# Graph layer and mixture of experts: token steps with PE and ACT in another order, and the overflow flag read one step later

### Which function is being tuned?

```
# both halves are residual; xn = layernorm(x)
keep    = (adj > 0) & (cumsum(adj > 0, axis=1) <= 64)      # first 64 neighbours of a row
nb_mean = keep @ xn / max(keep.sum(1), 1)
x1      = x + leaky_relu(xn @ W_line.T + b_line) + where(cnt > 0, leaky_relu(nb_mean @ W_nb.T + b_nb), 0)
xf      = layernorm(x1)
probs   = softmax(xf @ gate_w.T + bias)                    # 64 experts
topw, topi = top_k(probs, 8);  topw /= topw.sum() + 1e-8
out     = x1 + (silu(xf @ ws1) * (xf @ ws3)) @ ws2 + sum over the 8 experts of topw * expert(xf)
```

### Which lines change?

The extra-round check for tile i-1 (`find_more`) moves behind the search of tile i, and its last instruction now frees the sign buffer. Extra rows are added into `near` by the gathers themselves, without the buffer `more` and its adds on DVE. The top 8 are found on the raw scores, and one instruction masks the exponentials and sums them. DVE makes only the shift of the second layernorm; ACT scales the row, and ACT also makes the diagonal of 1/count. The three stores of a tile move from ACT's queue to SP's. ACT copies `z` one step later, right behind the sign; PE transposes the normalized row at the start of its step and does the neighbour average and projection at its end. The diff, cut to its core:

```diff
 # sync (SP)
+                if valid(-2):
+                    adj_load(i.back(-2))
+                if valid(-1):
+                    x_load(i.back(-1))
+                if valid(3):
...
+                    sp.dma_start(ranks_d[:, bass.ds(t.n, 1), :].rearrange("e a p -> e (a p)"), ...
+                    sp.dma_start(rows_d[bass.ds(t.n * P, P), :], row[t.slot(4)][:, :])\
...
+                    sp.dma_start(out[bass.ds(t.n * P, P), :], base[:, t.slot(2), :])\
 # gpsimd
+            def gather_more(t):
...
                 for k in range(NBR):
-                    gather(more[:, k, :], idx_more[:, k:k + 1], more_in[k])
+                    gather(near[:, t.slot(2), k, :], idx_more[:, k:k + 1], more_in[k], ALU.add)
+                for k in range(NBR):
+                    pool.wait_ge(more_in[k], 16 * done)
...
             def step(i, valid):
+                if valid(1):
+                    t = i.back(1)
+                    pool.wait_ge(flag_ready, t.n + 1)
+                    some = pool.value_load(flags[0:1, t.slot(2), 0:1], min_val=0, max_val=P)
+                    with pool.If(some > 0):
+                        for k in range(NBR):
+                            pool.wait_ge(near_in[t.slot(2)][k], 16 * (t.round(2) + 1))
+                        gather_more(t)
...
+                    pool.nop().then_inc(near_whole, 1)
                 if valid(0):
                     pool.wait_ge(idx_ready, i.n + 1)
...
 # scalar (ACT): sign(i+1), z(i-2), exp, tanh (i-3), sums_t(i-1), then
-                    act.wait_ge(nbr_ready, i.n - 1)
+                    act.wait_ge(sign_free, i.n - 1)
...
+                if valid(0):
+                    act.wait_ge(inv_done, i.n + 1)
+                    act.activation(mean_diag[:, :], ident[:, :], ACT.Copy, scale=inv_cnt[:, :])\
+                       .then_inc(diag_done, 1)
+                if valid(-1):
+                    zero_near(i.back(-1))
+                if valid(2):
+                    t = i.back(2)
+                    act.wait_ge(shift_done, t.n + 1)
+                    act.activation(row[t.slot(4)][:, 0:D], x1[:, t.slot(4), :], ACT.Identity,
+                                   scale=rstd[:, :], bias=shift[:, :]).then_inc(xf_done, 1)
+                    act.activation(xf_t[:, :, :], ps_xf, ACT.Copy).then_inc(xft_copied, 1)
                 if valid(3):
                     t = i.back(3)
                     act.wait_ge(ht_done, t.n + 1)
...
 # vector (DVE)
             def find_more(t):
+                dve.wait_ge(flag_ready, t.n + 1)
                 apart(dve)
+                some = dve.value_load(flags[0:1, t.slot(2), 0:1], min_val=0, max_val=P)
                 with dve.If(some > 0):
+                    one_more(t)
...
-                dve.tensor_scalar(mean_diag[:, :], ident[:, :], inv_cnt[:, :], None, ALU.mult)\
-                   .then_inc(nbr_ready, 1)
+                dve.nop().then_inc(sign_free, 1)
...
+                link.did(dve.tensor_scalar(neg_max[:, :], mx8[:, 0:1], -1.0, None, ALU.mult))
+                dve.match_replace(struck[:, :], mx8[:, :], ps_scores, STRUCK).then_inc(struck_done, 1)
+                dve.tensor_scalar(mask[:, t.slot(4), :], struck[:, :], 0.99 * STRUCK, None, ALU.is_lt)\
+                   .then_inc(mask_done, 1)
...
-                    r.did(dve.reciprocal(inv_sum[:, :], e_sum[:, :]))
-                    r.did(dve.tensor_scalar(probs[:, :], e_sb[:, :], inv_sum[:, :], None, ALU.mult))
-                    r.did(dve.max(top8[:, :], probs[:, :]))
+                    r.did(dve.scalar_tensor_tensor(out=e_top[:, :], in0=e_sb[:, :], scalar=1.0,
+                                                   in1=mask[:, tr.slot(4), :], op0=ALU.mult, op1=ALU.mult,
+                                                   accum_out=top_sum[:, :]))
...
-                dve.tensor_scalar(row[s4][:, 0:D], x1[:, s4, :], mv[:, 0:1], rstd[:, :],
-                                  ALU.subtract, ALU.mult).then_inc(xf_done, 1)
+                dve.scalar_tensor_tensor(out=shift[:, :], in0=mv[:, 0:1], scalar=-1.0, in1=rstd[:, :],
+                                         op0=ALU.mult, op1=ALU.mult).then_inc(shift_done, 1)
...
             def step(i, valid):
                 if valid(0):
                     find(i)
+                if valid(1):
+                    find_more(i.back(1))
+                if valid(0):
+                    take_inverse(i)
...
 # tensor (PE), order of a step before: sums and projection (i-1), ranks, g transposes, y (i-3),
 #   row transposes and scores (i-2), count_full (i+1), hidden product (i-2)
 # after: row transposes (i-2), ranks and g transposes (i-3), scores (i-2), count_full (i+1),
 #   hidden product (i-2), sums (i), y (i-3), projection (i)
```

More of the change, by code:

```diff
@@ L286, in graph_moe_kernel @@
         max_link = sem("max_link")
-        max_done = sem("max_done")
+        struck_done = sem("struck_done")
+        row_ready = sem("row_ready")
+        x_read = sem("x_read")
+        shift_done = sem("shift_done")
+        diag_done = sem("diag_done")
+        inv_done = sem("inv_done")
         exp_done = sem("exp_done")
@@ L339, in graph_moe_kernel @@
         LAG = 4
-        ROUTE = 8
+        ROUTE = 3
         STEPS = NT + LAG
@@ L394, in _, with x_load, step @@
             adj_load(Tile(0, 1))
[L396 to L400, removed]
+            def x_load(i):
                 if i.at_least(4):
-                    sp.wait_ge(xf_done, i.n - 3)
+                    sp.wait_ge(x_read, i.n - 3)
                     sp.wait_ge(sums_done, i.n - 3)
+                    apart(sp)
                 sp.dma_start(x_sb[:, i.slot(4), :], x[bass.ds(i.n * P, P), :]).then_inc(x_in[i.slot(4)], 16)
                 sp.dma_start(xn_sb[:, i.slot(4), :], xn_d[bass.ds(i.n * P, P), :]).then_inc(xn_in[i.slot(4)], 16)
+            x_load(Tile(0, 0))
+            def step(i, valid):
+                if valid(-2):
[3 more added lines that the diff above has]
+                if valid(3):
+                    t = i.back(3)
+                    sp.wait_ge(ranks_copied, t.n + 1)
+                    apart(sp)
+                    sp.dma_start(ranks_d[:, bass.ds(t.n, 1), :].rearrange("e a p -> e (a p)"),
+                                 ranks_sb[:, t.slot(4), :]).then_inc(ranks_out[t.slot(4)], 16)
+                    sp.wait_ge(row_ready, t.n + 1)
+                    sp.wait_ge(xf_done, t.n + 1)
+                    apart(sp)
+                    sp.dma_start(rows_d[bass.ds(t.n * P, P), :], row[t.slot(4)][:, :])\
+                      .then_inc(row_out[t.slot(4)], 16)
+                if valid(4):
+                    t = i.back(4)
+                    sp.wait_ge(base_done, t.n + 1)
+                    apart(sp)
+                    sp.dma_start(out[bass.ds(t.n * P, P), :], base[:, t.slot(2), :])\
+                      .then_inc(base_out[t.slot(2)], 16)
             run_steps(sp, STEPS, NT, LAG, step)
@@ L588, in step @@
                     sign(i.back(-1))
+                if valid(2):
+                    t = i.back(2)
+                    act.wait_ge(proj_done, t.n + 1)
+                    if t.at_least(1):
+                        act.wait_ge(z_read, t.n)
+                    act.activation(z_sb[:, :], ps_z[:, :], ACT.Copy).then_inc(z_copied, 1)
                 if valid(3):
                     t = i.back(3)
-                    act.wait_ge(max_done, t.n + 1)
+                    act.wait_ge(max_link, 2 * (t.n + 1))
+                    act.wait_ge(struck_done, t.n + 1)
                     if t.at_least(1):
-                        act.wait_ge(route_link, ROUTE * t.n)
+                        act.wait_ge(row_ready, t.n)
                     act.activation(e_sb[:, :], ps_scores, ACT.Exp, bias=neg_max[:, :], scale=1.0,
@@ L607, in step @@
                     act.activation(sums_t[:, :, :], ps_sums, ACT.Copy).then_inc(sums_copied, 1)
-                if valid(1):
-                    t = i.back(1)
-                    act.wait_ge(proj_done, t.n + 1)
+                if valid(0):
+                    act.wait_ge(inv_done, i.n + 1)
+                    if i.at_least(1):
+                        act.wait_ge(sums_done, i.n)
+                    act.activation(mean_diag[:, :], ident[:, :], ACT.Copy, scale=inv_cnt[:, :])\
+                       .then_inc(diag_done, 1)
+                if valid(-1):
+                    zero_near(i.back(-1))
+                if valid(2):
+                    t = i.back(2)
+                    act.wait_ge(shift_done, t.n + 1)
+                    if t.at_least(4):
+                        act.wait_ge(row_out[t.slot(4)], 16 * t.round(4))
+                    act.activation(row[t.slot(4)][:, 0:D], x1[:, t.slot(4), :], ACT.Identity,
+                                   scale=rstd[:, :], bias=shift[:, :]).then_inc(xf_done, 1)
+                    act.wait_ge(xft_done, t.n + 1)
                     if t.at_least(1):
-                        act.wait_ge(z_read, t.n)
```

(139 more changed lines are left out.)

99 lines of the change are left out of this document (40 added, 59 removed).

### What does the profiler show before the change?

The page is one execution under the profiler, slowest core; times in us unless marked ns, Lnnn a source line. Parts: engine busy times, 40 slices in busy tenths (PEclk is TensorE's granted clock), DMA queues, the critical chain, the costliest instruction groups (busy, mean ns, idle before and its releaser), DMA issues.

```text
span 2629.7 us, 40356 instructions
## 1 busy us (share of the span) xinstructions
PE 2172.3 (83%) x11969; PEld 1713.5 (65%) x11969; DVE 1946.7 (74%) x4442; ACT 1458.4 (55%) x1859; POOL 1263.5 (48%) x1065
## 2 busy tenths in 40 slices
PE   0388848888488758887886899999999999999997
PEld 0255525555355435555553788888888888888886
DVE  6588878888788879888883676676676666666763
ACT  6466635666365536565651555555555555555553
POOL 0344434343334334444341366566666565565664
PEclk9899979999799979999997999999999999999999
DMA  8867636767376547676632566666666666666663
GB/s 349 343 264 283 256 149 239 280 256 271 128 288 247 224 164 291 244 290 247 258 137 69 156 151 164 154 150 165 154 152 156 156 156 155 154 158 155 150 163 38
DMA packets 209640, 523.58 MB, mean 199 GB/s; under 512 B 50851, under 2 KB 152674, under 8 KB 199127
## 3 DMA queue, kind: packets, MB, share of 16 engines
q1 hardware_dynamic: 110854, 408.14, 41.4%
q0 software_dynamic: 74880, 92.55, 19.0%
q10 hardware_dynamic: 23632, 19.95, 2.3%
HBM read 510.74 MB, written 63.06 MB: 218 GB/s over the span
## 4 chain that ended last, share of the span: by engine, by line
PE 73%; issue 10%; ACT 5%; DVE 4%; DMA 4%; ACTq 3%; POOL 1%; DVEq 0%; POOLq 0%; SPq 0%
PE bank L1248 14%; PE bank L1250 13%; PE bank L1249 13%; PE bank L1216 10%; PE bank L1153 8%; PE bank L1165 4%; PE bank L1162 2%; PE bank L1283 2%; PE bank L1204 1%; PE bank L1182 1%; ACT sums_t L607 1%; DMA near<-xn_d,idx 1%; ACTq L626 1%; ACTq L630 1%; DVE idx_more L837 1%
## 5 line engine op out<-in xcount | busy, mean ns | idle before, releaser
L479 POOL DMA_INDIRECT near<-xn_d,idx x512 | 513.4, 1003 | 780.9 <-DVE idx L815 573.3
L815 DVE FIND_INDEX8 idx<-ones,sign_sb 128x8 uint32<-128x8200 bf16 x64 | 556.3, 8692 | 0.0
L530 POOL DMA_INDIRECT gathered<-rows_d,slot_ids x256 | 288.3, 1126 | 414.9 <-DVE slot_ids L1052 312.1
L550 POOL DMA_INDIRECT out<-y_sb,add_ids x256 | 434.3, 1697 | 105.7 <-issue 84.6
L582 ACT ACTIVATE sign_sb<-adj_sb,minus_half 128x8192 bf16<-128x8192 int32 x64 | 455.2, 7112 | 22.7 <-DMA adj_sb<-in_adj 22.7
L1248 PE MATMUL bank<-slots_high,w_high 128*128 128x512 f32 x1024 | 405.9, 396 | 6.0 <-issue 2.8
L1250 PE MATMUL bank<-slots_high,w_low 128*128 128x512 f32 x1024 | 399.9, 391 | 0.0
L1249 PE MATMUL bank<-slots_low,w_high 128*128 128x512 f32 x1024 | 399.3, 390 | 0.0
L663 ACT ACTIVATE silu<-bank 128x512 f32<-128x512 f32 x256 | 151.9, 593 | 444.0 <-PE bank L1250 444.0
L1071 DVE TENSOR_TENSOR eh_sb<-silu,bank 128x512 f32<-128x512 f32 x256 | 175.1, 685 | 250.6 <-ACT silu L663 250.6
L1065 DVE TENSOR_TENSOR w_low<-w_sb,w_high 128x1024 fp32r<-128x1024 f32 x192 | 234.3, 1221 | 90.0 <-ACT w_high L683 89.3
(11 more groups left out here) (141 smaller groups left out, 3654.1 us busy)
## 6 DMA issues: line engine op xcount, KB each, us to landing
adj_sb<-in_adj SPq DMA_DIRECT2D x64, 4096.0 KB
w_sb<-in_w SPq DMA_DIRECT2D x192, 512.0 KB, 4.1
rows_d<-row ACTq DMA_DIRECT2D x64, 160.0 KB
sign_sb<-in_x SPq DMA_DIRECT2D x8, 1024.0 KB, 8.1
xn_d<-adj_sb SPq DMA_DIRECT2D x8, 1024.0 KB, 8.0
x_sb<-in_x SPq DMA_DIRECT2D x64, 128.0 KB, 2.2
xn_sb<-xn_d SPq DMA_DIRECT2D x64, 128.0 KB, 2.5
near<-xn_d,idx POOLq DMA_INDIRECT x512, 2.7
```

Of the source, the lines that this page charges most:

```text
L479: pool.indirect_dma_start(out=out_ap, out_offset=None, in_=xn_d, in_offset=bass.IndirectOffsetOnAxis(idx_ap, 0), bounds_check=T - 1, oob_i ...
L530: pool.indirect_dma_start(out=gathered[s][:, q, :], out_offset=None, in_=rows_d, in_offset=bass.IndirectOffsetOnAxis(slot_ids[t.slot(4)][: ...
L550: pool.indirect_dma_start(out=out, out_offset=bass.IndirectOffsetOnAxis(add_ids[t.slot(4)][:, q:q + 1], 0), in_=y_sb[t.slot(2)][:, q, :], ...
L815: dve.max_index(idx[s][:, :], ones8[:, :], sign_sb[:, s, :]).then_inc(idx_ready, 1)
```

### How long did it take before?

| what | value |
|---|---|
| median of three runs | 2630.38 us (2625.58 to 2630.57) |
| profiled execution: its own time, its span | 2631.45 us, 2629.7 us |
| busy over the span: PE, DVE, ACT, GpSimd | 83%, 74%, 55%, 48% |
| adjacency to signs, ACT (line 582) | 64 times, mean 7112 ns |
| search, DVE (line 815) | 64 times, mean 8692 ns |
| clearing the gather buffer, ACT (line 575) | mean 1908 ns |
| hidden product of the shared MLP, PE (line 1216) | 512 matmuls, mean 735 ns |
| averaging the neighbours, PE (line 1153) | 2048 matmuls, mean 280 ns |

### Did it help?

The kernel now needs 3.7% less time.

The changed kernel takes 2531.76 us (median of four runs, 2529.07 to 2536.51) against 2630.48 us before: a ratio of 0.963, 95% interval 0.9611 to 0.9649, 98.7 us less. In the profiled executions the spans are 2529.5 and 2629.7 us.

What follows compares the result with a forecast made beforehand. No single engine was taken to bound a step; after the change a 17.3 us ring through ACT would. Saving 101 us on plain steps and 30 on extra rounds gave 2630 - 131 = 2500 us, range 2440 to 2565.

Steps and rivals of the forecast that it cites:

- 101 us from plain steps: Token stage, 63 steps: the new ring saves 1.6 us on each, 101 us in all.
- 30 us from the three extra rounds: Token stage: extra rounds keep search and marking, 17.4 us, but lose adds and part of the gather wait, 10 us each.
- What bounds a step: Token stage: no single engine bounds a step; the new ring through ACT's sign takes 17.3 us, DVE's work 16.8.
- The two terms that shrank: In the new ring: DVE's tail 6.9 us; row scaling, transposes and copies before the next sign about 2.4 us.
- The flag check in the search's shadow: DVE's step: the flag check runs while the search executes, so 0.98 us for the flag leaves DVE's tail.
- The strongest way to the other side: Token stage: flag check waits for the search, sign, z and tail follow; 25 us a step, about 3020 us; slower 0.09.
- The 37 us that the forecast put on one before: Token stage before the change: 63 steps at 18.9 us are 1191 of 1301.2 us, so an extra round costs about 37.

### Why was the prediction right on the steps and wrong on the extra rounds?

The forecast was 2500 us, 131 us less: 101 us from plain steps and 30 us from the three extra rounds. Measured were 2531.8 us, 98.7 us less, inside the stated range of 2440 to 2565. The main cause is the shorter ring of waits through ACT's sign in a plain step (one without an extra round), 96 us; the extra rounds lost 8 us where 30 were to be gained, and a shorter drain at the end, which no term stood for, made up 10 us of that by luck.

- **What bounds a step: right.** It was said that no engine is full, that after the change the step is the ring sign, copy of z, DVE's tail (its row work from z to the shift of the second layernorm), row scaling, transposes and copies, next sign, and that the ring takes 17.3 us. The trace after shows the ring closing without a gap at 17.9 us in one step and at 17.0 us in its neighbour (786.78 to 803.74), mean 17.27 us against 18.91 before. That is 59 x 1.63 = 96 us for the 59 plain steps behind the first, and it is the main cause of the measured gain.
- **Shown by the runs.** With the three stores alone put back into ACT's program, between the last copy and the next sign, the kernel took 2663 us: 131 us more, with DVE's program unchanged, and 1.3% more than the kernel before the change. With the copy of z alone put ahead of the sign it took 2510 us, 22 us less, again with DVE's program unchanged. So the ring through ACT sets the step, and not the amount of DVE's work alone; DVE's tail, 6.76 us, is one part of the ring.
- **The two terms that shrank.** From the end of DVE's tail to the next sign it was 4.82 us before and is 2.63 or 3.46 us now (forecast: about 2.4, from the row scaling on). The three stores and the clearing of the gather buffer stood in those 4.82 us. The forecast leaves them out of its 2.4 us without naming them, so it did not say that the gain hangs on the place of the stores. DVE's tail, from its start on z, went from 8.46 to 6.76 us (forecast 6.9).
- **The flag check in the search's shadow: right.** Put back alone to the end of DVE's step, it cost 0.90 us a plain step (forecast 1.0 us). The strongest way to the other side, that the sign would follow the whole search, did not come about: in a traced step the search started at 839.23 us and the sign was freed and started at 840.25, while the search ran to 847.92. The Trainium skill, Perfetto Trace Analysis, section "DVE / Act Engine Instruction (TENSOR_ADD, Activation, etc)", has the sequencer hand an instruction to a wait queue and go on to the next. By that rule the check runs beside the search, and the trace agrees.
- **The extra rounds: the step that failed.** It was taken that an extra round, which marks the found neighbours, searches and gathers again, loses DVE's adds and part of the wait for gathers, 10 us each, a size that was taken and not worked out from a row. It got 4.2 us longer: 33.4 us beyond a plain step before, 37.6 after, +8 us for three in place of -30. (The 37 us that the forecast put on one before were too many, as they spread the long first step, 28.89 us, over the three rounds.) Two costs had been put at nothing. The add moved into the gathers, where one takes 1.55 us on GpSimd instead of 1.00, eight in a row; with writing gathers, which leave out the sum, the kernel took 2519 us, 13 us less, and the extra round 33.2 us, 4.4 us less. And the check behind the search holds the sign buffer until the extra search has ended, so that 7 us of sign and z, hidden before, lie open (DVE waits 6.45 us for z); with the check at the end of the step an extra round cost about 31 us where the changed kernel, counted over the same two steps, has 38. If the two costs add up, some 11 us, the rest of the change took about 7 us off a round; no run had both of them out. The wait for the gathers did not go: the shared MLP's product that DVE needs stands in PE's program behind the sums that wait for them, and DVE waits 12.50 us for it, 12.25 us with the check at the end of the step.
- **Not counted: the drain.** From the start of the last search to the end it takes 10.2 us less; no run shows why.
- **What the parts are worth does not add up, and why.** With the stores alone moved out of ACT, the old kernel took 2639 us, no gain (ratio 0.9981 to 1.0047). The ring then ran at 16.5 us where nothing disturbed it, but the last gathers of a tile run into the 4 MB adjacency load, and one of them came 11.65 us after the start of its issue. The old kernel had the same collision, with landings of up to 10.2 us, and hid it: PE came to the sums a median of 9.6 us behind the start of the last gather, and 7.4 us, in 15 tiles less than 5, once the ring was shorter. PE, whose old order began a step with the sums, then waited. With the load held until the gathers had landed, the same kernel took 2582 us. The changed kernel avoids this: SP issues the load behind the stores, and these wait for ACT's copy of the ranks, which now comes last before the sign (803.58 us). So the load (806.00) goes out 3.3 us behind the last gather (802.72), and between 200 and 1180 us no landing that the profile tells takes over 3.7 us. The Trainium skill, Trainium Kernel Development and Optimization, section "Key Constraints", says that DMAs from the SP, ACT and POOL queues run on the same 16 DMA engines and interleave. The trace agrees that gathers from GpSimd's queue and the load from SP's get in each other's way: with the load held, the longest landing in that stretch is 3.4 us.
- **Open.** How much PE's new order and the leaner softmax are worth by themselves was not run. Nor is it shown why a plain step with stores moved and load held took 18.23 us in the old order, and not the 17.6 that the ring would have given.

### What carries over to other kernels?

Where no engine is full, follow the waits once round until they come back to the same operation, and add up that ring: what stands on the ring, three issues of stores among it, is paid for in every step, until another wait takes over. The stores held the sign back by 2.2 us, and a step got 1.9 us longer; the copy of z gave 0.40 us a step of the 0.7 that were hoped for. A shorter ring also takes away time that had hidden other waits, so look at which transfers land late already and who comes to need them sooner. A rare branch has to be costed with all that it holds back, a buffer and the later work of in-order engines, and not by its own instructions alone.

### What did the runs show of the hardware that was not expected?

PE waits up to 3.1 us for the row at the end of many steps now (69.1 us in 32 waits between 200 and 1180 us), and behind many of these waits, though not behind all, the granted clock is lower. The table by stretch: its length, busy time and instructions of PE, PE's weight loads, DVE, ACT and GpSimd, then granted clock (1.00 is full speed, 2.4 GHz), DMA share and GB/s. It shows the transposes to the hidden product in a step without such a wait, then in the step in which PE had waited 2.97 us.

```profile
801.60:804.00 2.40, 2.40 (x17) 1.80 (x17) 2.40 (x1) 1.44 (x5) 1.82 (x2) 1.00 0.23 62
...
818.90:822.40 3.50, 3.41 (x16) 2.66 (x16) 3.50 (x1) 1.79 (x5) 1.93 (x2) 0.53 0.11 27
822.40:826.00 3.60, 3.60 (x6) 1.52 (x6) 3.60 (x1) 3.60 (x1) 0.00 (x0) 0.51 0.80 232
```

At 0.53 and 0.51 (the lower of the two levels, 1.2 GHz) the four transposes of the gated product take 1.12 us instead of 0.66, and the ring's last part takes 3.46 us instead of 2.63. The mean granted clock of the kernel fell from 0.945 to 0.922 while it became faster.

A gather that adds costs GpSimd 1.55 us where one that writes costs 1.00, and a gather issued 1.2 us behind a 4 MB load came 11.65 us after the start of its issue, where the median gather of the same kernel, of those whose landing the profile tells, lands in 3.2 us.
